# Panel 0 with its row sets transposed apart: own rows loaded into ACC, and seven staging buffers for the keys of panels 2 to 0

### Which function is being tuned?

```python
x = x + attn(layernorm(x))          # softmax(causal(x qk x^T / 32)) x ov
h = layernorm(x)
w, idx = gate(h)                    # 16 experts, best 2 of 4 groups, top 4
y = sum over top 4 of w * ((silu(h w1[e]) * (h w3[e])) w2[e])
z = (silu(h ws1) * (h ws3)) ws2     # shared expert
x = x + y + z
```

### What was edited?

- Own rows for the residual are loaded into ACC's slot `i` itself, as soon as `fin` has read it; one load waited for the other in one buffer (XOWN) before. The residual is added in place.
- `norm2` writes to XNRM in place of ACC, so it does not wait for the store of x2; `xh`'s copy into ACC waits for that store.
- The lags of `norm2`, `split`, `xh`, `xl` and `gate` in panel 0 are changed; the drain after it has 6 steps with one `sh` group in each (7 without before). Those 6 groups stood behind the drain.
- The first transposed row set of a step stands behind its scores and is copied by ScalarE, the others stand behind `pv` and are copied by VectorE.
- The gate's matmuls are 16 (24 before): one pass against the high and the low part of the gate's weights at once.
- Keys of panels 2 to 0 (n >= 56) are staged in seven, then five buffers (three before): four of them lie where Q's weights stood.
- Conversions of expert weights: 38 by step 56, 6 in panel 0, 4 beside `sh` (32, 16 and none before).
- The sums of `z` 4 to 7 into x2 are issued behind the first gathers of the tiles; the gathers' queue had them ahead.

```diff
 def stage_of(n):
-    if n < 32:
-        return n % 7
-    return (n - 32) % 5 if n < 44 else (n - 44) % 3
+    if n < 56:
+        return n % 7 if n < 32 else (n - 32) % 5 if n < 44 else (n - 44) % 3
+    b = (n - 56) % 7 if n < 72 else (n - 72) % 5
+    return b if b < 3 else b + 4
...
         if kind:
             out.append((kind, i))
         out.extend(e for e in extra if e[0] == "xh")
+        if ntr[0] < n_tr:
+            tr(False)
...
-        tr_to(n_tr)
+        while ntr[0] < n_tr:
+            tr(True)
...
-    for s in range(NSLOT + 7):
+    for s in range(NSLOT + NDRAIN):
         extra = []
-        for kind, lag in (("norm2", 5), ("split", 6), ("xh", 7), ("xl", 7), ("fin", 2),
-                          ("ft", 3), ("ov", 4), ("ln2", 4), ("gate", 7)):
+        for kind, lag in (("norm2", 5), ("xh", 6), ("xl", 6), ("fin", 2), ("ft", 3), ("ov", 4),
+                          ("gate", 6), ("ln2", 4), ("split", 5)):
             if 0 <= s - lag < NSLOT:
                 extra.append((kind, s - lag))
-        unit("qk" if s < NSLOT else None, P0 + s, NSRC, NSRC, extra)
+        if s < NSLOT:
+            unit("qk", P0 + s, NSRC, NSRC, extra)
+        else:
+            unit("sh", s - NSLOT, NSRC, NSRC, extra)
     out.append(("escore", 0))
...
-            s.wait_ge(s_norm, NSRC)
-            s.dma_start(XOWN, x_own[0]).then_inc(s_xown, 16)
-            for m in range(NSLOT + 2):
-                if m < NSLOT:
+            for k in range(NSLOT + 3):
+                if k < NSLOT:
+                    s.wait_ge(s_fin, k + 1)
+                    s.dma_start(acc(k), x_own[k]).then_inc(s_xown[k % 4], 16)
...
                     s.wait_ge(s_res, m + 1)
-                    s.dma_start(x2_d[m], acc(m)).then_inc(s_x2[m % 2], 16)
-                    if m + 1 < NSLOT:
-                        s.dma_start(XOWN, x_own[m + 1]).then_inc(s_xown, 16)
+                    s.dma_start(x2_d[m], acc(m)).then_inc(s_x2[m % 4], 16)
...
-                    due = min(48, (i + max(0, i - P0)) * 48 // 84)
+                    due = i * 38 // P0 if i <= P0 else 38 + (i - P0) * 6 // 16
...
-                    v.tensor_add(acc(i), XOWN, score("ov", i)[:, :]).then_inc(s_res, 1)
+                    v.tensor_add(acc(i), acc(i), score("ov", i)[:, :]).then_inc(s_res, 1)
...
-                    s.wait_ge(s_x2[i % 2], 16 * (i // 2 + 1))
-                    norm(NSRC + i, acc(i), acc(i))
+                    if i >= 1:
+                        s.wait_ge(s_split, 2 * i)
+                    norm(NSRC + i, XNRM, acc(i))
...
-                    for part in range(3):
-                        for dch in range(8):
-                            cols = slice(dch * 128, (dch + 1) * 128)
-                            lhs = lane2(XLOT, i, D)[:, cols] if part == 1 else accb(i)[:, cols]
-                            goff = 128 if part == 2 else 0
-                            op = t.matmul(PS_TF[:, 512:528], lhs,
...
+                    for dch in range(8):
+                        t.matmul(PS_TF[:, 512:544], accb(i)[:, dch * 128:(dch + 1) * 128],
+                                 view(GW[:, dch * 16:(dch + 1) * 16], (128, 2), (1, 16)),
+                                 start=(dch == 0), stop=False)
...
             up(2)
             down(1)
+            for i in range(4, 8):
+                add_shared(g, i)
```

More of the change, by code:

```diff
@@ L31 @@
 NEARLY = 16
+NDRAIN = 6
 NSH = 32
@@ L81, in schedule @@
 def schedule():
-    out = []
+    out, by_vector = [], set()
     pend_pt, pend_pv = [], []
@@ L90, in load_to, with tr @@
             nload[0] += 1
[L92 to L95, removed]
+    def tr(vector):
+        out.append(("tr", ntr[0]))
+        if vector:
+            by_vector.add(out[-1])
+        ntr[0] += 1
     def unit(kind, i, n_load, n_tr, extra=()):
@@ L108, in unit @@
         load_to(n_load)
-        for e in extra:
-            if e[0] in ("norm2", "split"):
-                out.append(e)
+        out.extend(e for e in extra if e[0] == "norm2")
         if pv is not None:
@@ L116, in unit @@
             pend_pt.append(i)
-        tr_to(n_tr)
-        for e in extra:
-            if e[0] not in ("norm2", "split", "xh"):
-                out.append(e)
+        while ntr[0] < n_tr:
+            tr(True)
+        out.extend(e for e in extra if e[0] not in ("norm2", "xh"))
     for n in range(12):
         load_to(n + 1)
-        tr_to(n - 1)
+        while ntr[0] < n - 1:
+            tr(True)
     done = 12
@@ L128, in phase @@
         u = len(units)
-        last = u - 1 - skip
+        room = u - 1 - skip
+        each = [0] * skip + [nprod // room + (k < nprod % room) for k in range(room)] + [0]
+        n = done
         for k, (kind, i) in enumerate(units):
-            want = done + max(0, min(nprod, -(-nprod * (k + 1 - skip) // last)))
-            unit(kind, i, want, done + nprod if k == u - 1 else want - 2)
-        return done + nprod
+            unit(kind, i, n + each[k], n)
+            n += each[k]
+        return n
     qp = [("qp", 4 * g + j) for g in (3, 2, 1, 0) for j in range(4)]
@@ L143, in schedule @@
         done = phase(st[p], 8, 2)
-    for s in range(NSLOT + 7):
+    for s in range(NSLOT + NDRAIN):
         extra = []
-        for kind, lag in (("norm2", 5), ("split", 6), ("xh", 7), ("xl", 7), ("fin", 2),
-                          ("ft", 3), ("ov", 4), ("ln2", 4), ("gate", 7)):
+        for kind, lag in (("norm2", 5), ("xh", 6), ("xl", 6), ("fin", 2), ("ft", 3), ("ov", 4),
+                          ("gate", 6), ("ln2", 4), ("split", 5)):
             if 0 <= s - lag < NSLOT:
                 extra.append((kind, s - lag))
-        unit("qk" if s < NSLOT else None, P0 + s, NSRC, NSRC, extra)
+        if s < NSLOT:
+            unit("qk", P0 + s, NSRC, NSRC, extra)
+        else:
+            unit("sh", s - NSLOT, NSRC, NSRC, extra)
     out.append(("escore", 0))
[L153 to L157, removed]
+    early = [("sh", i) for i in range(NDRAIN, 13)]
+    early += [("rank", 0), ("sh", 13), ("z", 0), ("sh", 14), ("z", 1), ("sh", 15), ("z", 2),
+              ("z", 3), ("z", 4), ("token", 0), ("z", 5), ("z", 6), ("z", 7)]
     for e in early:
@@ L161, in schedule @@
             out.append(("shx", e[1]))
-    return out
-STEPS = schedule()
+    return out, by_vector
+STEPS, TR_BY_VECTOR = schedule()
 def counts(*kinds):
@@ L181 @@
 N_PVZ = counts("pv", "z")
-BY_VECTOR = {u for u in N_TRB if u[0] in ("xl", "gate")
-             or (u[0] == "tr" and (u[1] < 20 or u[1] % 2 == 0))}
+BY_VECTOR = TR_BY_VECTOR | {u for u in N_TRB if u[0] in ("xl", "gate")}
 TRB_USE = {n: u for u, n in N_TRB.items()}
@@ L236, in build_program @@
         s_ovw = sem("ov_weights_loaded")
-        s_stg = [sem(f"stage{i}_loaded") for i in range(7)]
+        s_stg = [sem(f"stage{i}_loaded") for i in range(11)]
         s_ln = sem("ln_stat_op_done")
@@ L256, in build_program @@
         s_acc = sem("attention_acc_updated")
-        s_xown = sem("own_rows_loaded")
+        s_xown = [sem(f"own_rows{i}_loaded") for i in range(4)]
         s_rl = sem("row_sum_inverted")
@@ L272, in build_program @@
         s_xrow = [sem(f"xrow{i}_stored") for i in range(2)]
-        s_x2 = [sem(f"x2_{i}_stored") for i in range(2)]
+        s_x2 = [sem(f"x2_{i}_stored") for i in range(4)]
         s_cnt = sem("expert_counts_done")
@@ L362, in build_program @@
         GWF = ACC[:, 7 * D:7 * D + 128]
-        XOWN = STG[:, 0:D]
+        XNRM = STG[:, 0:D]
         XHI = STG[:, D:2 * D].bitcast(BF16)
@@ L387, in build_program @@
         PRANK, PTOK = PS_TF[:, 0:512], PS_TF[:, 512:1024]
-        ZB = [STG[:, 0:D], STG[:, D:2 * D], STG[:, 2 * D:3 * D], PBF[:, :].bitcast(F32)]
+        ZB = [STG[:, 0:D], STG[:, D:2 * D], STG[:, 2 * D:3 * D], XLOT[:, :].bitcast(F32),
+              STG[:, 2 * D:3 * D], XLOT[:, :].bitcast(F32), SILG, H3G]
         def stg(n):
             b = stage_of(n)
-            return STG[:, b * D:(b + 1) * D] if b < 3 else acc(b + 5)
+            if b < 3:
+                return STG[:, b * D:(b + 1) * D]
+            return acc(b + 5) if b < 7 else acc(b - 7)
         def lane2(buf, i, n):
@@ L446, in wait_copied, with wait_x2_stored @@
                 t.wait_ge(s_ca, TRB_COPIES[use])
+        def wait_x2_stored(eng, m):
+            eng.wait_ge(s_x2[m % 4], 16 * (m // 4 + 1))
         def wait_trb_free(t, kind, i):
@@ L479, in early_sync @@
                     s.wait_ge(s_norm, before[-1] + 1)
+                if n == 56:
+                    s.wait_ge(s_qp, NSLOT)
                 src = x_own[i] if kind == "own" else x_seq[i * 128:(i + 1) * 128, :]
                 s.dma_start(stg(n), src).then_inc(s_stg[stage_of(n)], 16)
-            s.wait_ge(s_norm, NSRC)
-            s.dma_start(XOWN, x_own[0]).then_inc(s_xown, 16)
-            for m in range(NSLOT + 2):
-                if m < NSLOT:
-                    s.wait_ge(s_res, m + 1)
-                    s.dma_start(x2_d[m], acc(m)).then_inc(s_x2[m % 2], 16)
-                    if m + 1 < NSLOT:
```

(86 more changed lines are left out.)

### What does the profiler show before the change?

How to read it: one execution, slowest core, us unless ns; L and a number is a source line. 1 busy time by engine, 2 the same in 40 slices (tenths; PEclk the granted TensorE clock), 3 DMA queues, 4 the chain that set the end, 5 groups by cost and what they waited for, 6 DMA issues and landing times.

```text
span 1739.3 us, 25615 instructions; the slowest of 8 cores (1680.9 to 1739.3 us)
## 1 busy us (share of the span) xinstructions
PE 1425.5 (82%) x8335; PEld 713.6 (41%) x8335; DVE 735.4 (42%) x1280; ACT 657.1 (38%) x1046; POOL 392.2 (23%) x419
## 2 busy tenths in 40 slices
PE   3676787999999999666776985899989898997674
PEld 2333343444544544333443442444545454543231
DVE  6443454454645534344445800222222222223666
ACT  6554554654554533433432221333333332331010
POOL 1000000000000011100000423453435444444651
PEclk9888898999999999888887997999999999998897
DMA  9641827397766679999732139776686757666997
GB/s 217 164 109 61 146 73 146 98 141 144 134 130 120 121 97 146 159 169 168 177 92 70 25 47 271 275 225 229 186 281 234 226 167 216 217 194 208 326 394 280
DMA packets 90240, 299.34 MB, mean 172 GB/s; under 512 B 25920, under 2 KB 30272, under 8 KB 79360
## 3 DMA queue, kind: packets, MB, share of 16 engines
q0 software_dynamic: 55408, 176.15, 47.8%
q1 hardware_dynamic: 34704, 121.56, 20.4%
HBM read 483.89 MB, written 116.92 MB: 345 GB/s over the span
## 4 chain that ended last, share of the span: by engine, by line
PE 54%; DMA 30%; DVE 8%; issue 5%; ACT 2%; POOL 1%; SPq 0%; DVEq 0%; another core or an unknown queue 0%; ACTq 0%; POOLq 0%
DMA STG<-x_own 11%; PE PS_PV L864 10%; PE PS_SO L1238 7%; PE PS_SE L1238 6%; PE PS_PV L1255 6%; DMA OVB<-wup_d,WIDX 6%; PE PS_SO L838 5%; PE PS_SE L838 4%; DMA out<-OVB 4%; DMA ACC<-qk_img 3%; PE PS_T L787 2%; PE PS_SE L814 2%; DMA KV<-wdn_d,WIDX 2%; DMA STG<-x_seq 2%; PE PS_T L1212 1%
## 5 line engine op out<-in xcount | busy, mean ns | idle before, releaser
L864 PE MATMUL PS_PV<-KV,PTS 128*128 128x512 bf16 x608 | 155.3, 413 | 9.4 <-DVE ACC L628 9.4
L748 ACT COPY PTS<-PS_T 128x1024 bf16<-128x1024 bf16 (+1 forms) x88 | 85.2, 968 | 152.5 <-PE PS_T L851 152.5
L1307 ACT COPY PBF<-PS_T 128x1024 bf16<-128x1024 bf16 x79 | 80.0, 1012 | 135.2 <-PE PS_T L1212 135.2
L516 POOL DMA_DIRECT2D wup_d<-w_img x32 | 16.8, 525 | 482.2 <-PE PS_SO L838 358.0
L623 DVE SCALAR_TENSOR_TENSOR ACC<-ACC,SM,PS_PV 128x1024 f32<-128x1024 f32 x56 | 71.7, 1280 | 100.5 <-PE PS_PV L864 100.2
L864 PE MATMUL PS_PV<-VP,PTS 128*128 128x512 bf16 x480 | 110.5, 383 | 3.0 <-DVE ACC L623 2.0
L1340 DVE TENSOR_TENSOR STG<-STG,PS_SE 128x512 bf16<-128x512 f32 x40 | 27.5, 688 | 193.2 <-PE PS_SE L1238 193.2
L1352 DVE COPY Q<-PS_PV 128x512 f32<-128x512 f32 x79 | 54.7, 692 | 128.0 <-PE PS_PV L1255 120.4
L1255 PE MATMUL PS_PV<-KV,STG 128*128 128x512 bf16 x424 | 101.0, 381 | 6.9 <-DMA KV<-wdn_d,WIDX 5.4
L838 PE MATMUL PS_SO<-KV,Q 128*128 128x512 bf16 x432 | 102.5, 391 | 0.0
L864 PEld LDWEIGHTS PS_PV<-KV,PTS 128*128 128x128 bf16 x608 | 62.9, 106 | 86.5 <-issue 32.9
(11 more groups left out here) (219 smaller groups left out, 2852.9 us busy)
## 6 DMA issues: line engine op xcount, KB each, us to landing
y_d<-Q SPq DMA_DIRECT2D x79, 512.0 KB
wup_d<-w_img POOLq DMA_DIRECT2D x32, 1024.0 KB, 13.9
STG<-x_seq SPq DMA_DIRECT2D x46, 512.0 KB, 7.6
wdn_d<-w_img POOLq DMA_DIRECT2D x16, 1024.0 KB, 12.9
STG<-x_own SPq DMA_DIRECT2D x29, 512.0 KB, 5.8
ACC<-x_seq SPq DMA_DIRECT2D x18, 512.0 KB, 13.2
x_d<-ACC SPq DMA_DIRECT2D x16, 512.0 KB, 10.9
OVB<-x_d SPq DMA_DIRECT2D x16, 512.0 KB, 6.9
```

The source lines that it names most:

```text
L748: s.copy(pts(kind, i)[:, 0:w], PS_PT[:, 0:w]).then_inc(s_pts, 1)
L864: op = t.matmul(PS_PV[:, half * 512:(half + 1) * 512], src[:, kt * 128:(kt + 1) * 128], vslice(p, kt, half * 512, 512), start=(kt == 0), s ...
L1307: s.copy(lane2(XT, q, D), PXT).then_inc(s_xte, 1)
```

### How fast was the old version?

| | us |
|---|---|
| median of 3 executions | 1735.89 |
| lowest, highest | 1730.04, 1861.02 |
| the profiled execution's own time | 1740.83 |
| span of its slowest core (core 5) | 1739.3 |
| spans of the other cores | 1680.9 to 1720.8 |
| TensorE busy | 1425.5 (82% of the span) |
| VectorE, ScalarE, GpSimd busy | 735.4, 657.1, 392.2 |

### Faster or slower?

Run time went down by 8.0%.

The changed kernel takes 1592.43 us (median of 4, 1586.2 to 1596.6) against 1732.97 us on the same chip. The ratio is 0.9201, with a 95% interval of 0.9145 to 0.9257: 140 us less, where 91 to 94 us had been forecast.

A forecast was written before the change was run, and what follows sets the result against it. The prediction took panel 0 to be bound by one buffer, own-row loads alternating with residual additions while DMA engines were full. Its terms, 75 + 15 + 12 - 8 = 94 us saved, gave 1642 us, between 1605 and 1680.

The forecast's parts named there:

- a loss of 8 us: Ahead of panel 0: conversions crowding the earlier panels, where TensorE is 97% busy and DMA at 0.62, cost about 8 us.
- Staging buffers "change little": Earlier panels: staging buffers change little, for the same reason as the conversions' charge (TensorE 97% busy, DMA only 0.62); no size given.
- Panel 0, 75 us: Panel 0: with the own-row load off the path, a slot falls from 17.5 to 12.5 us, saving 15 x 5 = 75 us.
- strongest case against a gain: Panel 0: loads and x2 stores still take 17 us or more, dependent line paces slots at 17 us; about 1710 us.
- 15 us for six shared groups moved into the drain: Behind panel 0: six shared groups of 3.45 us move into the drain, where TensorE idles; 15 of 21 us saved.
- 12 us for the first weight gather: Behind panel 0: the first weight gather, 25.40 us of bare waiting, overlaps the last four z sums; 12 us saved.

The follow-up runs named there:

- a second kernel with that spread: Changed kernel with own rows loaded one after another and conversions spread as before (16 of 48 in panel 0): 1676.97 us, against 1617.44 us of the changed kernel, same chip.

### Why was the prediction wrong?

**The main cause.** The forecast was 1642 us, between 1605 and 1680, and the kernel took 1592.43. On core 5 the span became 150.9 us shorter: 57.8 us by the start of the last panel (panel 0), 65.8 in it, 33.6 behind it, and 6.3 lost in the tiles. There are two causes of similar size. In panel 0 the DMA engines were full (a share of 1.00 from 700 to 750 us) with conversions of weights, and the loads of own rows, one after another and 16 to 23 us each, had to share them. Moving ten of sixteen conversions out and loading own rows early shortened the panel from 237 to 177 us on core 5, and with both undone it took 249 us. Ahead of that panel TensorE waited 56 us for copies of transposed row sets, and 17 us after the change. With the sets' place, engine and spread as before, the panel started at 620.9 us in place of 571.2 (629.0 before the change).

**The step that failed: the time ahead of panel 0, priced at a loss of 8 us.** "Against it stand about 8 us for the conversions that now crowd the earlier panels" was the forecast's only term for that time; the transposed sets, a part of the change, got no price at all, and no reason was given for that. The stretch was judged from one window, 500 to 600 us, where TensorE is 97% busy. But from 115 to 300 us TensorE was busy for 138 of 185 us at a granted clock of 0.88, with DMA at 0.50. Measured: a gain of 58 us there on core 5, 47 in the median of the cores. With the two sets of a step put side by side behind the scores the panel started 28 us later, and with their copies shared between ScalarE and VectorE by the old rule 17 us later in the median (29 on core 5). The charge for the conversions did not show either. In the stretch where they crowd most, behind the 21st exponential, the kernel takes 265.4 us with either spread of them. With the old spread panel 0 even started 8 us later in the median, because it issues two conversions just ahead of a load of rows, which then took 15 to 20 us in place of 6 to 10. In a second kernel with that spread the load took 11 to 14 us on three cores, and they started as early as those of the changed kernel.

**Staging buffers "change little": wrong in the changed kernel.** With three buffers in it the panel started 21 us later in the median, behind key loads of 24 to 27 us. The argument was that DMA stood at 0.62; the changed kernel has it at 0.99 from 300 to 570 us. A term was read from the state before that the change removes.

**Panel 0, 75 us: near in size, the mechanism only half right.** Between the first and the last residual addition 65.8 us were gained; a slot takes 13.1 us and not 12.5. The forecast named the serial load of own rows as the bound and full DMA engines as what made it slow. The runs give the second more weight: from the kernel with both undone, early loads alone give 37 us, moving the conversions alone 51 us, and both together 73 us. With early loads and the conversions left in the panel, a slot waits for its store of x2 instead (20 to 37 us for each of the six in the chain), so one transfer is only exchanged for another. The forecast's strongest case against a gain, that loads and stores still take 17 us or more, came true for two slots (stores of 18.78 and 21.45 us), and for no more, since the conversions went.

**Behind the panel, 15 us for six shared groups moved into the drain and 12 us for the first weight gather: 33.6 measured** from the last addition to the first tile's matmul, against 27. No run takes the two terms apart, so that each was right is not shown. The trace has the six groups in the drain, and the first gather issued at 884.5 us, before the last matmul of `z` (903.7 us). Of this 6.3 us are given back in the tiles: right behind the first tile the chain waits 27.72 us for gathered rows and 21.99 us for down weights.

### What carries over to other kernels?

Price every part of a change in the stretch where it acts: a stretch in which neither TensorE nor DMA is full has a chain of short waits to give, and one busy window does not speak for its neighbours. When a serial transfer bounds a stage whose DMA engines are full, ask first what fills them: loading earlier without making room hands part of the wait to the next transfer on the path. Where an engine works through its list in order, look at what stands ahead of a short operation that others wait for: here a copy of 0.6 us came late because a load of rows was waited for just before it. And when work is moved in time, judge the buffers of the stage that receives it at its new load.

### What was not expected of the hardware?

- The transfers of GpSimd's queue (q0), all of which read f32 and write bf16 here, are dear. From 640 to 860 us of the kernel before (15 conversions from DRAM to DRAM and 24 loads of shared weights) they took 80.8% of the DMA engines' time for 22.94 MB, and the plain transfers of SyncE's queue (q1) 17.6% for 12.57 MB. That is 3.5% against 1.4% per MB, 2.5 times as much. But the MB are those of the bf16 side (a conversion counts 1024 KB and reads twice that), so per MB read it is 1.8% against 1.4%. No run separates the cast from the kind of queue.
- A quiet second effect of short waits is the clock. TensorE's granted clock from 115 to 300 us rose from 0.88 to 0.95 with fewer gaps before its matmuls (138 us busy before, 165 after), and from 0.77 to 1.00 between 700 and 750 us, where both kernels are in panel 0, though not at the same step. A matmul of 512 columns (the scores, L877 of the changed kernel) takes 376 to 379 ns at the higher level and up to 634 ns at the lower; start to start, 980 of them on core 5 stand 215 to 216 ns apart and 32 stand 426 to 427 ns. The Trainium skill ("TensorE: Matmul & The Clock Gate", What's actually happening) gives two such levels, 1.2 and 2.4 GHz; the two distances, one twice the other, agree with them.
- The tiles' part, untouched by every experiment, took from 655.5 to 668.8 us in the median of the cores on one chip. No run explains this.
